# Attention in three passes per step: state sums, gate, features and token units in another order, and three row buffers

**Trace summary.** How to read it: one execution, slowest core, us unless ns; L and a number is a source line. 1 busy time by engine, 2 the same in 40 slices (tenths; PEclk the granted TensorE clock), 3 DMA queues, 4 the chain that set the end, 5 groups by cost and what they waited for, 6 DMA issues and landing times. The chain is left out here.

```text
span 654.5 us, 15172 instructions
## 1 busy us (share of the span) xinstructions
PE 501.4 (77%) x6118; PEld 352.6 (54%) x6118; DVE 400.5 (61%) x802; ACT 284.9 (44%) x606; POOL 362.6 (55%) x267
## 2 busy tenths in 40 slices
PE   5999989998999989999914443239779779687680
PEld 2446656666667666666714443236476476464550
DVE  6215668657974766666747777874957947851110
ACT  1045555545554555555204442027444544536420
POOL 8314845548555755555500000274887888888855
PEclk9998969989997999999955555558789698696895
DMA  6120012222132222222242000011443444443222
GB/s 226 30 54 2 3 49 75 75 67 72 48 89 52 70 67 75 76 75 53 59 116 57 0 0 1 10 36 43 56 85 60 57 84 57 60 84 38 42 24 25
DMA packets 45139, 36.86 MB, mean 56 GB/s; under 512 B 5843, under 2 KB 39187, under 8 KB 44949
## 3 DMA queue, kind: packets, MB, share of 16 engines
q1 hardware_dynamic: 33236, 25.72, 14.9%
q0 software_dynamic: 11264, 8.72, 10.4%
q10 hardware_dynamic: 576, 1.54, 0.6%
HBM read 12.76 MB, written 16.96 MB: 45 GB/s over the span
## 5 line engine op out<-in xcount | busy, mean ns | idle before, releaser
L714 POOL TENSOR_TENSOR prob<-prob,cst 125x1000 f32<-125x1000 f32 x48 | 102.5, 2134 | 103.3 <-ACT prob L618 103.3
L1319 POOL DMA_INDIRECT out<-y,idx_add x64 | 100.9, 1577 | 17.8 <-issue 15.6
L1199 PE MATMUL bank<-takenT,w_sb 128*128 128x512 f32 x128 | 78.3, 751 | 16.1 <-issue 11.3
L618 ACT COPY prob<-ps_score 125x1000 f32<-125x1000 f32 x48 | 47.6, 993 | 98.0 <-PE ps_score L410 98.0
L1297 POOL DMA_INDIRECT taken<-rows_dram,idx x64 | 70.9, 1108 | 19.3 <-issue 18.1
L1469 DVE TENSOR_TENSOR slot_hot<-numbers,bank 125x4096 bf16<-125x4096 bf16 x18 | 78.9, 4412 | 0.0
L838 DVE TENSOR_TENSOR prob<-ps_score,cst 125x1000 f32<-125x1000 f32 x48 | 57.5, 1198 | 31.6 <-PE ps_score L410 31.5
L1286 POOL TENSOR_TENSOR carrier<-cst 1x1 f32<-1x1 f32 x25 | 11.3, 452 | 103.3 <-DVE idx L1482 88.9
L1238 ACT ACTIVATE takenN<-taken 128x128 f32<-128x128 f32 x64 | 26.2, 482 | 89.7 <-DMA taken<-rows_dram,idx 89.7
L1208 PEld LDWEIGHTS bank<-w_sb,hidden 128*128 128x128 f32 x512 | 58.4, 192 | 3.8 <-issue 3.8
L1208 PE MATMUL bank<-w_sb,hidden 128*128 128x128 f32 x512 | 58.5, 275 | 0.0
(11 more groups left out here) (173 smaller groups left out, 939.2 us busy)
## 6 DMA issues: line engine op xcount, KB each, us to landing
rows_dram<-row_sb SPq DMA_DIRECT2D x16, 404.3 KB
out<-row_sb SPq DMA_DIRECT2D x16, 375.0 KB
w_sb<-in_L_ffn_W SPq DMA_DIRECT2D x16, 256.0 KB
r_in<-smooth SPq DMA_DIRECT2D x32, 93.8 KB, 3.5
e_in<-s_norm SPq DMA_DIRECT2D x32, 93.8 KB, 2.1
cst<-in_consts SPq DMA_DIRECT2D x1, 1575.0 KB
xin<-in_x ACTq DMA_DIRECT2D x4, 375.0 KB, 7.2
taken<-rows_dram,idx POOLq DMA_INDIRECT x64, 2.8
```

The lines of the kernel that those rows point to most:

```text
L618: act.copy(prob[no % 2][:, 2:4, :, :, :].rearrange("p g t e i -> p g (t e i)"), ps_score[0:C, 2:4, 0:BATCH * 2 * C]).then_inc(high_copied, 1)
L714: pool.tensor_tensor(high, high, const("mask", C).rearrange("p (g i) -> p g i", g=4)[:, 2:4, :].unsqueeze(2) .broadcast_to([C, 2, BATCH, 2 ...
L1199: pe.matmul(ps_H[u % 2][:, :], w1_sb[it.slot][:, f * 128:(f + 1) * 128], takenT[:, k * 512:(k + 1) * 512], start=True, stop=True).then_inc ...
L1319: pool.indirect_dma_start(out=out_rows[:, :], out_offset=bass.IndirectOffsetOnAxis(ap=idx_add[it.slot][:, g:g + 1], axis=0), in_=y[it.slot ...
```

**Starting point.**

| what | us |
|---|---|
| time before, median of 3 runs (650.25 to 656.05) | 650.38 |
| the profiled execution: its time, its span | 656.3, 654.5 |
| busy in the span: PE, DVE, POOL, ACT | 501.4, 400.5, 362.6, 284.9 |
| starts of TensorE's scores (L410) in one ordinary step and at its end | 265.21, 270.12, 275.82, 281.44 |
| short VectorE work in that step: L891, L894, L851 (one) | 0.51, 0.28, 0.42 |
| ScalarE's wait for the scores (L618) in the whole span, 48 times | 98.0 |
| TensorE's matmul wait before the values' first state products (L428) for the copy of q, window 110 to 325, 11 times | 10.1 |

**Computes.**

```python
x_diff = concatenate([zeros, xt[:, 1:] - xt[:, :-1]], axis=1)
x_emb = einsum('btc,dc->btd', x_diff, W_ve) + b_ve
h = ((ewma(x_emb) + flip(ewma(flip(x_emb)))) * 0.5) @ W_lin.T + b_lin
x = layernorm(h)
q, k, v = x @ wq.T + bq, x @ wk.T + bk, x @ wv.T + bv      # 8 heads of 16
scores = einsum('bihd,bjhd->bhij', q, k) / 4 * decay       # gamma_h ** (i - j), 0 for j > i
h = h + silu(x @ wg.T + bg) * einsum('bhij,bjhd->bihd', scores, v)
# then: layernorm, router, top 1024 tokens of each of 8 experts, two-layer FFN, weighted add
```

**Change tried.** The order of the units within a step is changed on all engines. The state sums of an item move from the third pass of the step before to the first pass of its own step, ahead of its first values. Both gate halves move from pass two to pass one, and the first halves of q and k from pass one to pass two; the third token unit (keys with v) moves from pass two to pass three. VectorE's state scan, norm rows, smoothing and keys, and ScalarE's copies, follow that order. The scores wait for the half of k that they read. The gate's two matmuls now use both row groups. Three row buffers replace two.

```diff
@@ -70,20 +71,24 @@
     order = [("n0", 0), ("n1", 0), ("w", 0), ("r0", 0), ("r1", 0)]
     for n in range(-1, B + 1):
         own, after, before = 0 <= n < B, n + 1 < B, n >= 1
-        if after:
-            order += [("q0", n + 1), ("k0", n + 1), ("q1", n + 1), ("k1", n + 1)]
         if n in SPREAD_AT:
             order += [("r0", SPREAD_AT[n]), ("r1", SPREAD_AT[n])]
         if own:
+            order += [("s", n)]
+        if after:
+            order += [("g0", n + 1), ("g1", n + 1), ("q1", n + 1), ("k1", n + 1)]
+        if own:
             order += [("a0", n)]
         if after:
-            order += [("u0", n + 1), ("u1", n + 1), ("u2", n + 1), ("g0", n + 1), ("g1", n + 1)]
+            order += [("u0", n + 1), ("u1", n + 1)]
         if n in VARIANCE_AT:
             order += [("w", VARIANCE_AT[n])]
+        if after:
+            order += [("q0", n + 1), ("k0", n + 1)]
         if own:
             order += [("a1", n)]
         if after:
-            order += [("s", n + 1)]
+            order += [("u2", n + 1)]
         if before:
             order += [("o0", n - 1), ("o1", n - 1)]
         if n in NORM_AT:
...
@@ -397,8 +402,8 @@
 
             def scores(it, b):
                 no = batch_no(it, b)
-                if b == 0:
-                    pe.wait_ge(read["k1"], it + 1)
+                if b < 2:
+                    pe.wait_ge(read[f"k{1 - b}"], it + 1)
 
                 if no:
                     pe.wait_ge(low_masked, no)
@@ -416,8 +421,6 @@
                 out = claim(f"a{b}", it)
                 if b == 0:
                     pe.wait_ge(state_done, it + 1)
-                    for k in range(3):
-                        pe.wait_ge(read[f"u{k}"], it + 1)
                 begun = False
                 for t in range(BATCH):
                     c = first_of(b) + t
@@ -471,8 +474,6 @@
             def feature_units(it, k):
 
                 slot = it % PER_BLOCK
-                if k == 0:
-                    pe.wait_ge(e_loaded[slot], (it // PER_BLOCK + 1) * 64)
                 for name, w, at in (("q", 0, 0), ("k", 1, 64)):
                     ps = claim(f"{name}{k}", it)
                     pe.matmul(ps[:, 0:HALF * C], w_raw[at:at + CH + 2, w, :], e_in[slot][at:at + CH + 2, half_of(k)],
@@ -483,6 +484,13 @@
                 return pe.matmul(ps[0:C, t * 2 * D:(t + 1) * 2 * D],
                                  e_in[it % PER_BLOCK][at:at + CH + 2, chunk(NC - 2 - 2 * k + t)],
                                  w_raw[at:at + CH + 2, 1:3, :].rearrange("p w d -> p (w d)"), start=True, stop=True)
+
+            def gate_units(it):
+                slot = it % PER_BLOCK
+                pe.wait_ge(e_loaded[slot], (it // PER_BLOCK + 1) * 64)
+                for k, at in enumerate((0, 64)):
+                    pe.matmul(claim(f"g{k}", it)[:, 0:HALF * C], w_raw[at:at + CH + 2, 3, :],
+                              e_in[slot][at:at + CH + 2, half_of(k)], start=True, stop=True).then_inc(filled[f"g{k}"], 1)
 
             def token_units(it):
                 ps = [claim(f"u{k}", it) for k in range(2)]
@@ -492,15 +500,11 @@
                         if t:
                             m.then_inc(filled[f"u{k}"], 1)
 
-            def last_tokens_and_gate(it):
+            def last_token_unit(it):
                 ps = claim("u2", it)
-                for k in range(2):
-                    m = token_unit(it, ps, 2, k, 0)
-                    if k:
-                        m.then_inc(filled["u2"], 1)
-                    pe.matmul(claim(f"g{k}", it)[:, 0:HALF * C], w_raw[64:64 + CH + 2, 3, :],
-                              e_in[it % PER_BLOCK][64:64 + CH + 2, half_of(k)],
-                              start=True, stop=True).then_inc(filled[f"g{k}"], 1)
+                for t in range(2):
+                    m = token_unit(it, ps, 2, t, 0)
+                m.then_inc(filled["u2"], 1)
 
             def state_unit(it):
                 pe.wait_ge(keys_read, it * 3 + 3)
@@ -541,11 +545,13 @@
             def step(n, own, after, before, last):
                 if own is not None:
                     scores(own, 1)
-                if after is not None:
-                    feature_units(after, 0)
-                    feature_units(after, 1)
                 if n in SPREAD_AT:
                     spread_units(SPREAD_AT[n])
+                if own is not None:
+                    state_unit(own)
+                if after is not None:
+                    gate_units(after)
+                    feature_units(after, 1)
                 if own is not None:
                     values(own, 0)
                 if n < 0:
@@ -555,9 +561,10 @@
                     scores(own, 2)
                 if after is not None:
                     token_units(after)
-                    last_tokens_and_gate(after)
                 if n in VARIANCE_AT:
                     variance_unit(VARIANCE_AT[n])
+                if after is not None:
+                    feature_units(after, 0)
                 if own is not None:
                     values(own, 1)
                 if n < 0:
@@ -565,7 +572,7 @@
 
                 if after is not None:
                     scores(after, 0)
-                    state_unit(after)
+                    last_token_unit(after)
                 if before is not None:
                     output_units(before)
                 if n in NORM_AT:
@@ -601,7 +608,7 @@
 
             def features(it, k):
                 act.wait_ge(filled[f"q{k}"], it + 1)
-                if k == 0 and it >= 2:
+                if k == 1 and it >= 2:
                     act.wait_ge(valued, batch_no(it - 1, 0))
                 src = bank_of(f"q{k}", it)[:, 0:HALF * C]
                 for e in range(2):
@@ -619,11 +626,12 @@
                          ps_score[0:C, 2:4, 0:BATCH * 2 * C]).then_inc(high_copied, 1)
 
             def rows(it, k):
-                if k == 0 and it >= 2:
-                    act.wait_ge(h2_out[it % 2], it // 2 * 16)
-                    act.wait_ge(rows_out[it % 2], it // 2 * 16)
+                slot = it % ROW_BUFFERS
+                if k == 0 and it >= ROW_BUFFERS:
+                    act.wait_ge(h2_out[slot], it // ROW_BUFFERS * 16)
+                    act.wait_ge(rows_out[slot], it // ROW_BUFFERS * 16)
                 act.wait_ge(filled[f"o{k}"], it + 1)
-                act.copy(row_sb[it % 2][:, k * HALF:(k + 1) * HALF, 0:D + E],
+                act.copy(row_sb[slot][:, k * HALF:(k + 1) * HALF, 0:D + E],
                          bank_of(f"o{k}", it)[0:C, 0:HALF * (D + E)].rearrange("p (c d) -> p c d", d=D + E)
                          ).then_inc(read[f"o{k}"], 1)
 
...
@@ -660,29 +668,29 @@
 
             def keep_logits(it):
                 act.wait_ge(row_done, it + 1)
-                act.copy(logits[:, :, it * E:(it + 1) * E], row_sb[it % 2][:, :, D:D + E]).then_inc(logits_kept, 1)
+                act.copy(logits[:, :, it * E:(it + 1) * E], row_sb[it % ROW_BUFFERS][:, :, D:D + E]).then_inc(logits_kept, 1)
 
             keep_rstd(0)
 
             def step(n, own, after, before, last):
                 if own is not None:
                     copy_scores(own, 1)
-                if after is not None:
-                    features(after, 0)
-                    features(after, 1)
                 if n in SPREAD_AT:
                     keep_rstd(SPREAD_AT[n])
+                if after is not None:
+                    gates(after)
+                    features(after, 1)
 
                 if own is not None:
                     copy_scores(own, 2)
                 if after is not None:
                     values_out(after, 0)
                     values_out(after, 1)
-                    values_out(after, 2)
-                    gates(after)
+                    features(after, 0)
 
                 if after is not None:
                     copy_scores(after, 0)
+                    values_out(after, 2)
                 if last is not None:
                     keep_logits(last)
                 if before is not None:
...
@@ -920,35 +928,35 @@
             def step(n, own, after, before, last):
                 j = SMOOTH_AT.get(n)
                 if own is not None:
+                    states(own)
                     mask_low(own, 1)
+                if n in SPREAD_AT:
+                    norm_rows(SPREAD_AT[n])
                 if last is not None:
                     norm_stats(last, 0)
                     norm_stats(last, 1)
                     norm_moments(last)
-                if j:
-                    smooth_diff(j)
-                if n in SPREAD_AT:
-                    norm_rows(SPREAD_AT[n])
                 if own is not None:
                     gated_out(own, 0)
 
                 if own is not None:
                     mask_low(own, 2)
                 if after is not None:
-                    for k in range(3):
-                        keys(after, k)
+                    keys(after, 0)
+                    keys(after, 1)
```

(34 more changed lines are left out.)

**Effect.** Change in run time: +2.1%.

The changed kernel takes 666.21 us (median; 664.47 to 674.38), the kernel before 652.6 us beside it (650.25 to 656.05): a ratio of 1.0206, 95% interval 1.0144 to 1.0268. It is slower by 2%, and the time lies close to the forecast 668, but the profile shows that it gets there by another road: most steps became faster, and a few much slower.

A forecast was written before the change was run, and what follows sets the result against it. The prediction took TensorE's program order to set the pace. It added about 0.9 us a step (14 in 16 steps) and about 1.5 us in each of three spread steps, and forecast 668 us, range 655 to 680.

The forecast's parts named there:

- the direction: Whole kernel: slower by over 1% at 0.72, within 1% at 0.15, faster by over 1% at 0.13.
- the place of one loss: Three steps that spread the norms: the gate waits behind them on ScalarE, about 1.5 us each.
- the loss in every step: All 16 steps: state sums directly ahead of the values that need them, about 0.9 us a step, 14 in all.
- the sign in ordinary steps: Ordinary step, 16.23 us before: it was to become longer, by about 0.9 us.
- the scan of the states: Pass one, VectorE: product starts at 1.75, scan ends 2.43 us later at 4.2; values start at 4.25, not 3.54.
- The first pass was to grow by 0.7 us: Pass one of an ordinary step: values start later behind the states, so it takes 5.6 us, 0.7 more.
- The second pass was to be held up by VectorE: Pass two: VectorE has first keys ready at 9.4; the pass ends near 11.4 us, against 10.61 before.
- The third pass was to grow by 0 to 0.4 us: Pass three: last token unit, without a gate beside it, replaces sums of like length; 0 to 0.4 us more.
- the other way that the forecast named: Strongest rival: VectorE overlaps better, TensorE fills every gap, 0.95 us a step returned, 635 us; faster by over 1% 0.13.
- the third row buffer: Row buffers: a third gains nothing, since no row copy waits for a store.

**Why the prediction was right in its total and wrong in its sum.**

**What made the kernel slower.** In three of sixteen steps (steps 2, 6 and 10, counted from 0, the spread steps, in which the norms of a block of four items are spread) TensorE waits more than 3 us for a PSUM bank. The change puts the gate four places behind the spread norms in the order of the banks, and puts states and mask ahead of the norm rows on VectorE. So the gate's second half waits for ScalarE's copy, which waits for VectorE: TensorE idles 3.2 to 3.6 us in each of these steps, and its clock then falls to half for a time. With the norm rows put ahead of the states, and nothing else altered, the kernel took 643.38 us in place of 666.21. With the wait kept and TensorE given products to fill it, 655.23 us. By their ratios to the kernel before (1.0206, 0.9991, 0.9867) the loss of clock is worth 2.1% (0.0215 of 652.6, 14 us), the wait itself 1.2% (8 us), and the rest of the change gains 1.3% (9 us). The medians alone give 11.0 us for the clock and 11.9 for the wait, so which of the two is larger for the whole kernel is not settled. Within the three spread steps of the profiles it is 18.1 us of clock and 9.2 of waiting; over the first fifteen steps together, filling the wait gained 12.2 us (275.17 to 262.95), because other steps became longer.

**Right: the direction, and the place of one loss.** The forecast of 668 us (655 to 680) held the time. It said that in the spread steps the gate would wait behind the norms on ScalarE, and that is half of the chain that was found: ScalarE itself waits for VectorE, which does states and mask first. That the total came out close is luck. The forecast had about 7 us more in the three spread steps and 12 more in the other thirteen; measured in the profiles, up to the start of the sixteenth step, were 22.3 us more in the three and 12.5 us less elsewhere.

**Wrong: the size of that loss.** The forecast had 1.5 us for each spread step on top of the loss in every step. Measured were 3.9, 5.8 and 12.6 us over the kernel before. The first pass alone went from 6.59 to 12.11 us in the third of them. The forecast did not see that TensorE would stand idle for over 3 us in each, and gave no price for what follows: the next two passes took 18.44 us at a granted clock of 0.52, against 11.33 us at 1.00 before. The Trainium skill, in "TensorE: Matmul & The Clock Gate", Part 1, says that the array runs at half rate after idleness. The trace agrees in the third of these steps: the values behind the wait took 1.90 us, and 1.07 us when the wait was filled.

**Wrong: the sign in ordinary steps.** The forecast had 0.9 us more for each step; measured were 0.8 us less (16.23 to 15.45). The step that failed is the scan of the states (VectorE's running sum over an item's chunks, which the first values need), taken as 2.08 us from the trace before and put on TensorE's path. In 12 of the 16 steps of the changed kernel it takes 0.49 us. In the kernel before it took 2.08 to 2.14 us in 15 of 16 steps: in the step that the forecast read it started 0.39 us behind a GpSimd mask of 2.13 us and ended 0.34 us behind it. The change moved it ahead of that mask. With states and VectorE's mask exchanged again, the scan fell back under GpSimd's mask, took 2.08 us, TensorE waited 1.31 us for it, and the step went to 17.12 us. The Trainium skill, in "SBUF — State Buffer", section "Who interferes with whom", says that a VectorE instruction with two SBUF inputs contends with a GpSimd instruction that reads SBUF, and that the port pair they share is an exclusive lock. The trace agrees: the scan has two SBUF inputs, the mask reads SBUF, and the scan's end came 0.35 us after the end of the mask.

**The other terms of an ordinary step.** The first pass was to grow by 0.7 us through the states and shrank by 0.47: the states were ready 2.5 us into it, not 4.2. The second pass was to be held up by VectorE; it is, but little: the first keys were done after some 7.3 us and not 9.4, most of the difference being the scan, and TensorE waited 0.61 us for the copy of v. The pass took 5.03 us, 0.67 less than before. The third pass was to grow by 0 to 0.4 us; it grew by 0.36. So ordinary steps went nearly the other way that the forecast named (VectorE's pieces overlap better than their sum, TensorE fills every gap, 0.95 us less a step, 635 us), though through a shorter scan and not through better overlap: 0.8 us less a step, and 643.38 us with the norm rows first.

**The two steps behind the second spread step.** Step 7 grew from 17.50 to 20.57 us. There the smoothing of a block delays the states until GpSimd's mask runs; the scan took 2.07 us and TensorE waited 1.30 us for it. In step 8 the kernel before had a stretch at the lower clock (0.84 over the step) and the changed one had none, and it took 4.4 us less. No experiment separates these two.

**Not tested alone:** the third row buffer, and the gate's use of both row groups. The forecast put the buffer at nothing because no row copy waits for a store. In the kernel before one did, for 0.7 us, after the last scores; in the changed kernel none did. No run shows what the buffer gains or costs.

**What to carry to other kernels.**

A duration in a trace can hold a wait for another engine: before an instruction's time goes into a sum, look at its shortest case, and at what the other engine did while it ran. When units that take turns on buffers are dealt anew, check for the rare steps too who stands N places behind the rare unit, and put the work that frees its buffer first on every engine of that chain. A wait of TensorE of some 3 us may be paid twice: here, over the three steps that had one, it cost 18.1 us in clock and 9.2 in itself.

**What the runs showed of the hardware.**

The same idleness of TensorE had very different consequences. In the second spread step (3.22 us idle) the two passes behind it took 11.54 us at a granted clock of 0.94; in the third (3.17 us idle) 18.44 us at 0.52, although TensorE was busy in all of these 18.44 us. Being busy did not bring the full clock back at once. The stretch behind the second spread step:

```profile
167.31:178.85 11.54, 11.05 (x172) 8.39 (x168) 10.05 (x13) 4.84 (x13) 7.26 (x3) 0.94 0.15 37
```

A small instruction can be stretched many times over beside a GpSimd one. VectorE's product on 125 by 6 numbers (L899 before, L907 after) took 0.16 to 0.17 us at its shortest and 2.10 at its longest, with a median of 1.00 before and 1.48 after; in step 11 of the changed kernel it started under a GpSimd mask and took 1.50 us:

```profile
268.65 2.14 POOL L722 TENSOR_TENSOR prob<-prob,cst 125x1000 f32<-125x1000 f32 x1
...
269.32 1.50 DVE L907 SCALAR_TENSOR_TENSOR row_sb<-moments,row_sb 125x6 f32<-125x6 f32 x1
```
